# First attention: weights loaded as 16 rows and turned on TensorE, two key chunks written straight into the score operand, mask fill on GpSimd

### What does this kernel compute?

```python
# per core: x (2, 256, 128), ctx_1024 (2, 1601, 128), mask (2, 256, 1601); 16 heads, d_k = 8
def attention_0(query, key, value, mask, Wq, bq, Wk, bk, Wv, bv, Wo, bo):
    Q = einsum('bsd,hdk->bhsk', query, Wq) + bq
    K = einsum('bsd,hdk->bhsk', key, Wk) + bk
    V = einsum('bsd,hdk->bhsk', value, Wv) + bv
    scores = einsum('bhqk,bhsk->bhqs', Q, K) / 8
    scores = where(mask == 0, -1e9, scores)
    soft = softmax(scores, axis=2)                  # over the queries
    out = einsum('bhqs,bhsv->bhqv', soft, V)
    return concat_heads(out) @ Wo.T + bo

x = x + attention_0(layernorm(x), ctx, ctx, mask, ...)
x = x + moe_0(layernorm(x), ...)
x = x + attention_1(layernorm(x), ctx, mask_1, ...)
x = x + moe_1(layernorm(x), ...)
```

### What does the change do?

The three weight tensors are read as 16 rows of 1,024 numbers into unused softmax buffers; TensorE turns them with eight 16-row transposes each into score banks, and ScalarE writes them in place, the 4 heads of group 0 first and fourfold for k and q. The biases come as rows and are turned too. For group 0 of the first entry, key chunks 0 and 1 are projected with fourfold weights (job `kd`): ScalarE writes the high part into all of `k_op`, VectorE the remainder into rows 32 to 63 and 96 to 127, and no DMA places them; chunks 0 and 1 are projected a second time at units 5 and 8 for groups 1 to 3. The mask fill goes from VectorE to GpSimd. The order of loads, jobs and warming matmuls shifts.

```diff
-    K0_PLACED = tuple((c,) for c in range(NC))
-
-
-    lead_in = [("ctxT", 0, 0), ("bias",), ("k", 0, 0), ("q", 0, 0), ("mask", 0, 0), ("ctxT", 0, 1)]
+    K0_DIRECT = (0, 1)
+    K0_PLACED = tuple((c,) for c in range(len(K0_DIRECT), NC))
+
+
+    lead_in = [("ctxT", 0, 0), ("kd", 0, 0), ("q", 0, 0), ("mask", 0, 0), ("ctxT", 0, 1)]
     at = {u: [] for u in range(UNITS)}
 
     def place(job, b, u):
         at[b * U + u].append(job)
 
-    for u, job in ((0, ("k", 0, 1)), (1, ("mask", 0, 1)), (2, ("v", 0, 0)), (3, ("ctxT", 0, 2)), (4, ("v", 0, 1)),
-                   (5, ("k", 0, 2)), (6, ("mask", 0, 2)), (6, ("ctxT", 0, 3)), (7, ("k", 0, 3)), (8, ("q", 0, 1)),
-                   (9, ("v", 0, 2)), (10, ("mask", 0, 3)), (11, ("v", 0, 3))):
+    for u, job in ((0, ("kd", 0, 1)), (1, ("mask", 0, 1)), (2, ("v", 0, 0)), (2, ("ctxT", 0, 2)), (3, ("k", 0, 2)),
+                   (4, ("v", 0, 1)), (5, ("ctxT", 0, 3)), (5, ("k", 0, 0)), (6, ("mask", 0, 2)), (7, ("k", 0, 3)),
+                   (8, ("k", 0, 1)), (9, ("v", 0, 2)), (9, ("q", 0, 1)), (10, ("mask", 0, 3)), (11, ("v", 0, 3))):
         place(job, 0, u)
     for g in range(2, G):
         place(("q", 0, g), 0, NT * g - 6)
     hi_by = {"act": [j for j in order if j[0] in "qk" and early(j)],
              "dve": [j for j in order if j[0] in "qk" and not early(j)]}
 
-    fill_at = {0: (0, 1), 3: (0, 2), 6: (0, 3)}
-    fill_at |= {NT + 17 + 2 * c: (1, c) for c in range(NC)}
+    fill_at = {1: (0, 2), 4: (0, 3)}
+    fill_at |= {NT + 15 + 2 * c: (1, c) for c in range(NC)}
     CTX_DMAS = 2 if SK % P else 1
 
     with ExitStack() as ctx:
...
+        bk_in = sb("bk_in", [1, P])
         bq_rows = sb("bq_rows", [G, CP, W])
-        bq_cols = sb("bq_cols", [P, G])
+        bk_rows = sb("bk_rows", [1, CP, W])
+        bias_cols = sb("bias_cols", [P, G + 2])
+        bq_cols, bk_rep, bk_col = bias_cols[:, 0:G], bias_cols[:, G:G + 1], bias_cols[:, G + 1:G + 2]
+        wk_rows = sb("wk_rows", [D, CP, W])
...
+        w_stage = [x[0:H, :, :].rearrange("h a b -> h (a b)") for x in e[2:5]]
+        w_turned = [x[:, :, :].rearrange("p h q -> p (h q)")[:, 0:P] for x in score[0:3]]
+        bias_turned = score[3][:, :, :].rearrange("p h q -> p (h q)")[:, 0:G + 2]
...
+            def load_w(i, w):
+                sp.dma_start(w_stage[i], w.rearrange("h d k -> h (d k)")).then_inc(s_w_in[i], 16)
+
             sp.dma_start(sh.resid[:, :, :], a["x"].rearrange("b (q p) d -> p (b q) d", p=P)).then_inc(s_x, 16)
+            load_w(1, Wk)
+            load_w(0, Wq)
             load_ctx(0)
-            with nc.allow_non_contiguous_dma(reason="narrow weights, once"):
-                sp.dma_start(w_in[:, 1, :, :], Wk.rearrange("h d k -> d h k")).then_inc(s_wk, 16)
-                sp.dma_start(w_in[:, 0, :, :], Wq.rearrange("h d k -> d h k")).then_inc(s_wq, 16)
-                sp.dma_start(bq_in[:, :], bq.rearrange("(g h) k -> g (h k)", g=G)).then_inc(s_b, 16)
-                sp.dma_start(bk_col[:, :], bk.rearrange("h (k o) -> (h k) o", o=1)).then_inc(s_b, 16)
+            sp.dma_start(bq_in[:, :], bq.rearrange("(g h) k -> g (h k)", g=G)).then_inc(s_b, 16)
+            sp.dma_start(bk_in[:, :], bk.rearrange("(o h) k -> o (h k)", o=1)).then_inc(s_b, 16)
             load_mask(0, slice(0, BANK), s_mask_head)
             load_ctx_rest(0)
-            with nc.allow_non_contiguous_dma(reason="narrow weights, once"):
-                sp.dma_start(w_in[:, 2, :, :], Wv.rearrange("h d k -> d h k")).then_inc(s_wv, 16)
-                sp.dma_start(bv_all[:, :], bv.rearrange("(o h) k -> o (h k)", o=1).to_broadcast([P, P])).then_inc(s_wv, 16)
+            load_w(2, Wv)
             load_mask(0, slice(BANK, SK), s_mask)
+            sp.dma_start(bv_all[:, :], bv.rearrange("(o h) k -> o (h k)", o=1).to_broadcast([P, P])).then_inc(s_bv, 16)
...
+            wait_emptied(sp, ("k", 0, 1))
             for g in range(1, G):
                 place_k(0, g, 0, SK, s_k[g])
...
             pool.wait_ge(s_id, 2)
             nc.gpsimd.tensor_scalar(sh.ident_bf[:, :], sh.ident[:, :], 1.0, 1.0, ALU.mult, ALU.mult).then_inc(s_id, 1)
 
+            def fill_chunk(b, c):
+
+                s0, r = CH[c]
+                pool.wait_ge(*((s_mask, 16 * (b + 1)) if c else (s_mask_head, 16 * (b + 1))))
+                if b and c == 0:
+
+                    pool.wait_ge(s_filled, jobs.filled(("mask", b - 1, NC - 1)))
+                nc.gpsimd.tensor_scalar(fill[:, :, s0:s0 + r], mask_i[:, :, s0:s0 + r], 0.0, MASK_FILL,
+                                        ALU.is_equal, ALU.mult).then_inc(s_fill, 1)
+
             pool.wait_ge(s_b, 32)
+            nc.gpsimd.tensor_scalar(bk_rows[:, :, :], bk_in[:, 0:W].unsqueeze(1).to_broadcast([1, CP, W]), 1.0, 1.0,
+                                    ALU.mult, ALU.mult).then_inc(s_b_rows, 1)
             nc.gpsimd.tensor_scalar(bq_rows[:, :, :], bq_in[:, :].unsqueeze(1).to_broadcast([G, CP, W]), 0.125, 1.0,
-                                    ALU.mult, ALU.mult).then_inc(s_bq, 1)
-            pool.wait_ge(s_wq, 16)
-            for g in range(G):
-                src = w_in[:, 0, g * HG:(g + 1) * HG, :].rearrange("d h k -> d (h k)")
-                nc.gpsimd.tensor_scalar(wq_rows[:, g, :, :], src.unsqueeze(1).to_broadcast([D, CP, W]), 0.125, 1.0,
-                                        ALU.mult, ALU.mult).then_inc(s_wq_rows, 1)
+                                    ALU.mult, ALU.mult).then_inc(s_b_rows, 1)
             for x in vn:
                 nc.gpsimd.memset(x[:, :, :], 0.0).then_inc(s_zero, 1)
             nc.gpsimd.memset(wo_wide[:, :, :, :], 0.0).then_inc(s_wide, 1)
...
                     preparations += split_w1(pair, src, k)
             assert len(preparations) <= U
 
+            fill_chunk(0, 0)
             pool.wait_ge(s_const, 1)
             place_q(("q", 0, 0))
+            fill_chunk(0, 1)
+            pool.wait_ge(s_w[0], 1)
+            for g in range(1, G):
+                src = w_in[:, 0, g * HG:(g + 1) * HG, :].rearrange("d h k -> d (h k)")
+                nc.gpsimd.tensor_scalar(wq_rows[:, g, :, :], src.unsqueeze(1).to_broadcast([D, CP, W]), 0.125, 1.0,
+                                        ALU.mult, ALU.mult).then_inc(s_wq_rows, 1)
             pool.wait_ge(s_zero, SLOTS)
             for n in range(UNITS):
                 b, u = divmod(n, U)
                 scaled_v(n)
+                if n in fill_at:
+                    fill_chunk(*fill_at[n])
                 for job in at[n + 1] if n + 1 < UNITS else []:
                     if job[0] == "q":
                         place_q(job)
...
-                    pe.wait_ge(s_wq_rows, G)
+                    pe.wait_ge(*((s_wq_rows, g) if g else (s_wq_first, 1)))
                     pe.wait_ge(ln.s_out, 1)
                     mm = nc.tensor.matmul(bk_[:, 0:SQ], wq_rows[:, g, :, :].rearrange("d c w -> d (c w)"),
                                           sh.xnT[:, b * SQ:(b + 1) * SQ], start=True, stop=True)
-                elif j[0] == "bias":
-                    pe.wait_ge(s_bq, 1)
-                    mm = nc.tensor.transpose(bk_[:, 0:G], bq_rows[:, :, :].rearrange("g c w -> g (c w)"), sh.ident[0:G, 0:G])
+                elif j[0] == "kd":
+                    _, b, c = j
+                    s0, r = CH[c]
+                    wait_emptied(pe, ("ctxT", b, c))
+                    pe.wait_ge(s_wk_first, 1)
+                    mm = nc.tensor.matmul(bk_[:, 0:r], wk_rows[:, :, :].rearrange("d c w -> d (c w)"),
+                                          ctxT[b][:, s0:s0 + r], start=True, stop=True)
                 elif j[0] == "k":
                     _, b, c = j
                     s0, r = CH[c]
...
                     _, b, c = j
                     wait_emptied(pe, ("ctxT", b, c))
-                    pe.wait_ge(s_wv, 32)
...
                 s0, r = KT[t]
                 if t == 0:
                     pe.wait_ge(s_qop, HG * (q_jobs.index(("q", b, g)) + 1))
-                if b == g == 0 and t in [4 * chunks[0] for chunks in K0_PLACED]:
+                if b == g == 0 and t in [4 * c for c in K0_DIRECT]:
+                    pe.wait_ge(s_kd, t // 4 + 1)
+                    wait_emptied(pe, ("kd", 0, t // 4))
+                elif b == g == 0 and t in [4 * chunks[0] for chunks in K0_PLACED]:
                     pe.wait_ge(s_k0[[4 * chunks[0] for chunks in K0_PLACED].index(t)], 16 * CP)
                 elif t == 0:
                     pe.wait_ge(s_k[g], 16 * CP * (b + 1 if g else 1))
...
 
             pe.wait_ge(s_id, 3)
             keep_warm(nc, attn_acc[:, 0, 0:P], sh.ident_bf[:, :], sh.ident_bf[:, :], 20)
+            def turn_w(i):
+
+                pe.wait_ge(s_w_in[i], 16)
+                rows = w_stage[i].rearrange("h (d k) -> h k d", k=DK)
+                for k in range(DK):
+                    mm = nc.tensor.transpose(w_turned[i][:, k * H:(k + 1) * H], rows[:, k, :], sh.ident[0:H, 0:H])
+                mm.then_inc(s_w_turned[i], 1)
+
```

(106 more changed lines are left out.)

### What does the profiler show before the change?

The page is one execution under the profiler, slowest core; times in us unless marked ns, Lnnn a source line. Parts: engine busy times, 40 slices in busy tenths (PEclk is TensorE's granted clock), DMA queues, the critical chain, the costliest instruction groups (busy, mean ns, idle before and its releaser), DMA issues. The chain is left out here.

```text
span 657.1 us, 15436 instructions; the slowest of 8 cores (652.4 to 657.1 us)
## 1 busy us (share of the span) xinstructions
PE 605.0 (92%) x5582; PEld 359.3 (55%) x5582; DVE 454.6 (69%) x1084; ACT 457.5 (70%) x1302; POOL 292.8 (45%) x437
## 2 busy tenths in 40 slices
PE   5679999999999969689999999999999999999877
PEld 3334322452222336256777777677777777777635
DVE  3378999889888763576776667675766676676355
ACT  2279999899999955365666767575666676776434
POOL 2102214233545500246465655657667667644224
PEclk9599999999999999989999999999999999999979
DMA  6225830000000000100000001000000000000000
GB/s 110 83 63 125 265 86 18 1 2 2 1 1 1 1 1 1 37 1 1 2 1 1 2 1 34 1 2 1 1 2 1 22 21 1 2 2 1 1 1 17
DMA packets 25729, 15.21 MB, mean 23 GB/s; under 512 B 14387, under 2 KB 23477, under 8 KB 25526
## 3 DMA queue, kind: packets, MB, share of 16 engines
q1 hardware_dynamic: 25654, 14.22, 8.6%
HBM read 10.67 MB, written 0.26 MB: 17 GB/s over the span
## 5 line engine op out<-in xcount | busy, mean ns | idle before, releaser
L791 ACT ACTIVATE a_e<-a_score,a_neg_max 128x256 f32<-128x256 f32 (+1 forms) x416 | 189.8, 617 | 17.6 <-DVE a_neg_max L886 17.5
L1677 DVE TENSOR_SCALAR_CACHE_REDUCE a_e<-a_score,mask_fill 128x577 f32<-128x577 f32 (+1 forms) x128 | 131.7, 1048 | 46.6 <-PE a_score L1460 46.6
L886 DVE TENSOR_REDUCE a_neg_max<-a_score 128x2 f32<-128x512 f32 (+1 forms) x208 | 136.9, 683 | 35.4 <-PE a_score L688 34.2
L1621 POOL TENSOR_SCALAR a_e<-a_e,a_recip 128x1601 f32<-128x1601 f32 x64 | 102.0, 1604 | 125.2 <-DVE a_recip L1689 125.2
L791 ACT ACTIVATION_READ_ACCUMULATOR a_e<-a_score,a_neg_max 128x1 f32 (+1 forms) x416 | 132.0, 351 | 0.0
L1524 ACT ACTIVATE a_eT<-a_bank 128x512 f32<-128x512 f32 (+1 forms) x160 | 77.6, 534 | 43.9 <-PE a_bank L1425 43.8
L1531 ACT ACTIVATE a_e<-a_e,a_least 128x1601 f32<-128x1601 f32 x64 | 103.6, 1622 | 1.6 <-DVE a_least L1684 1.6
L1425 PE MATMUL a_bank<-ident,a_e 128*128 128x128 f32 (+1 forms) x832 | 99.4, 276 | 2.8 <-POOL a_e L1621 2.8
L1437 PE MATMUL a_bank<-a_eT,v 128*64 128x128 f32 (+1 forms) x1664 | 98.0, 275 | 0.7 <-DVE a_eT L1653 0.7
L1437 PEld LDWEIGHTS a_bank<-a_eT,v 128*64 128x64 f32 (+1 forms) x1664 | 90.2, 137 | 13.8 <-issue 12.7
L1425 PEld LDWEIGHTS a_bank<-ident,a_e 128*128 128x128 f32 (+1 forms) x832 | 89.6, 140 | 7.1 <-issue 3.1
(11 more groups left out here) (219 smaller groups left out, 662.7 us busy)
## 6 DMA issues: line engine op xcount, KB each, us to landing
a_k_op<-a_k_parts SPq DMA_DIRECT2D x28, 100.1 KB, 2.2
a_mask_i<-in_mask_BxSxS_ik SPq DMA_DIRECT2D x2, 1089.0 KB, 9.3
a_mask_i<-in_mask_BxSxS_ik SPq DMA_DIRECT2D x2, 512.0 KB, 7.6
a_ctx_rows<-in_ctx SPq DMA_DIRECT2D x2, 512.0 KB
a_wkv_in<-in_L_xattn_Wkv SPq DMA_DIRECT2D x1, 1024.0 KB
a_ctx_rows<-in_ctx SPq DMA_DIRECT2D x2, 256.0 KB, 3.1
a_wq_in<-in_L_xattn_Wq SPq DMA_DIRECT2D x1, 512.0 KB
a_w_e_in<-in_L_ffn_ew SPq DMA_DIRECT2D x1, 512.0 KB
```

Of the source, the lines that this page charges most:

```text
L791: ex = nc.scalar.activation(e[n % SLOTS][0:r, i, :], score[w % SCORES][0:r, i % 2, :], ACT.Exp, bias=neg_max[n % SLOTS][0:r, i:i + 1], acc ...
L886: nc.vector.tensor_reduce(neg_max[n % SLOTS][0:r, w % 2 * 2:w % 2 * 2 + 2], score[w % SCORES][0:r, :, :], AX.X, ALU.max, negate=True).then ...
L1621: nc.gpsimd.tensor_scalar(x, x, recip[u % SLOTS][:, 0:1], 1.0, ALU.mult, ALU.mult).then_inc(s_norm, 1)
L1677: nc.vector.tensor_scalar(e[u % SLOTS][:, w], taken(i, half), sh.mask_fill[:, b * QT + q:b * QT + q + 1], None, ALU.add, ALU.min, accum_ou ...
```

### What were the times without the change?

| | us |
|---|---|
| three runs | 658.85 median (657.45 to 659.51) |
| the profiled execution | 658.92, span of its slowest core 657.1 (the cores: 652.4 to 657.1) |
| ScalarE busy over the span | 457.5 (70%) |
| TensorE busy | 605.0 (92%) |
| VectorE busy | 454.6 (69%) |
| GpSimd busy | 292.8 (45%) |

### Faster or slower?

Change in run time: +0.65%.

The changed kernel takes 662.45 us (median of 4 runs, 662.26 to 663.33) against 658.28 us before (median of 4 runs, 657.45 to 659.51): ratio 1.0065, 95% interval 1.0044 to 1.0085, so 0.65% slower where 650 us had been forecast. The profiled execution's slowest core spans 660.8 us.

The account below looks back on a forecast made before the run. ScalarE was taken to pace the attention, so an earlier start counts to the end: 10.4 us gained at the third unit minus 1.4 us of evictions gives 9.0, and 658.85 - 9.0 = 649.85, or 650 us, range 645 to 655.

Parts of the forecast that it names:

- The third unit starts near 21 instead of 31.45: Opening of the first attention: mask chunk 1 turns near 20, so the third unit starts 10.4 us earlier.
- first score: Opening: the first score matmul, behind the rest of the context and the Wv rows, estimated at 15 us instead of 25.51.
- The rest of the mask: Opening loads: 1,089 KB, issued near 6 to 8 us behind fuller queues, in at about 18.
- the sum: Whole kernel: 10.4 us from the earlier third unit minus 1.4 us of evictions, 9.0 us carried to the end.
- Fill on GpSimd is about 1 us: Mask fill in the opening: about 1 us on GpSimd, from another row's 1,601 columns in 1,604 ns.
- VectorE loses its fills, which is off the path: Attention units: VectorE loses its 0.70 us fills, counted as no gain since ScalarE paces.
- The rival that GpSimd's fills hold up v, and that the key rows of groups 1 to 3 come late: Attention: GpSimd's v scaling and late key placing wait the early start away, 660 us; chance of any slower outcome 0.03.
- Two more evictions, 1.4 us: Units of the first entry: key chunks 0 and 1 projected again for groups 1 to 3, two 0.69 us ScalarE evictions.

### Why was the prediction wrong?

**The main cause of the slower kernel.** It is the mask fills of the second batch entry on GpSimd. With those four alone put back on VectorE, at their old units, the changed kernel took 656.15 us, 0.34% below before, instead of 662.45 us; with nothing but the fills moved to GpSimd (to the units where the changed kernel has them) the old kernel took 663.63 us instead of 658.91. A fill of 1,024 columns takes 3.63 us there. Three of them, one in every second unit (starts 4.2 us apart, with 0.44 us of v scaling between them), leave GpSimd no gap, and the third is followed by a q placement of 1.85 us (GpSimd writes the queries of the next group into the score operand). The scaling of v for the next value matmuls then starts 5.0 us after its reciprocal is ready (0.8 us in the old kernel), TensorE waits 2.9 us for it, and scores, maxima and exponentials stop behind it: units 36 to 38 take 7.5 us instead of 3.8. On half of the cores TensorE's granted clock then fell, on two to 0.50 (1.2 GHz) in 104 to 108 us after 1.1 us of work in 4, and the next four units took up to 9.2 instead of 7.2 us. These four cores are also the ones that ended last (658.0 to 660.8 us, the others 655.1 to 655.5), though at most 2.0 us of that was lost there. With the same four fills on GpSimd, but three units apart and ahead of the q placements, the kernel took 658.66 us: 3.8 of the 6.3 us come from where the fills stand in the queue, and not from GpSimd's load.

**"The third unit starts near 21 instead of 31.45."** Nearly right. TensorE reached it at 22.14, after a first score at 17.25 (forecast 15). The rows of Wv were in at 14.93; behind them stood 2.3 us of TensorE's own work, the turning of these rows and of context chunk 1 and the warming matmuls. The rest of the mask was in at 17.51 (forecast 18). But the sum counted the gain on TensorE (9.3 us) and then carried it on as a gain for ScalarE, which had 7.5 us at unit 1 and 6.8 us at unit 2. Part of the difference is new work on VectorE: the remainder of the second direct key chunk takes 1.54 us there, and unit 2's maximum, which ScalarE waits for, comes only behind it.

**"Fill on GpSimd is about 1 us."** This is the first step that failed, a term that was mis-sized: 3.63 us (3.71 us from its start to that of the next operation), against 0.69 us on VectorE. It was carried over from an f32 row with one multiply (1,601 columns in 1,604 ns), but this one reads int32, compares and writes bf16. Another row of the old kernel's trace, the q placement (256 f16 columns in 0.46 us, 1.8 ns a column), would have warned that GpSimd's rate is no constant. The Trainium skill, "GPSIMD Engine Reference", section 4.1 Engine selection, calls one-input elementwise work on GpSimd "roughly line-rate". The f32 row agrees with that, the mask fill does not: 3.63 us is 5.3 times VectorE's time, and here the measurement decides. Which part of it (int32 input, comparison, bf16 output) is slow was not tried.

**"VectorE loses its fills, which is off the path."** In the steady part that is so: units 24 to 36 take 22.3 us with the fills on either engine. But the sum weighed only the engine that gives the work away and put the load on GpSimd at nothing. The rival that GpSimd's fills hold up v, and that the key rows of groups 1 to 3 come late, was named, at 660 us, with a chance of 0.03 for any slower outcome. Its first half is what happened. Its second half did not: in the trace no score matmul of the changed kernel waits more than 0.1 us for copied key rows, on any core.

**"Two more evictions, 1.4 us."** The second step that failed. The sum charged the two repeated projections of key chunks 0 and 1 with ScalarE's time alone. The lead of 7.5 us fell to 1.6 us by unit 13, since units 1 to 13 took 34.2 us instead of 28.3: 5.9 us, not 1.4. ScalarE's own work in them grew by only 1.9 us on core 2 (25.92 against 24.06 us); the rest is waiting. With the second entry's fills on VectorE, the second projections left out as well (groups 1 to 3 then read zeros there) and the jobs back at their old units, these units took 28.6 us and the kernel 650.21 us, so the forecast's number comes out only where neither loss exists. ScalarE does not pace these units as it does the steady stretch (19.62 of 20 us busy), which was taken as the measure. What holds them up is a ring: two PSUM banks for all jobs, and VectorE empties a job's bank only behind the next unit's two maxima. A unit with two jobs followed by one with a job makes TensorE wait for a bank (1.55, 1.49 and 1.55 us in the changed kernel, once 1.55 us in the old one), the next scores come late, and ScalarE runs dry. The old kernel with its own jobs merely paired in this way took 662.25 us instead of 658.82. How the 5.9 us divide between the two added projections and the pairing was not measured in the changed kernel; pairing alone, in the old one, cost 2.0 us on the median core and 3.7 us on the two where the clock fell as well.

**The fills in the opening.** These are better off on GpSimd, which has little else to do there: with all fills on VectorE the changed kernel took 658.48 us, 2.3 us more than with only the second entry's on VectorE, as a 0.69 us fill lengthened the wait for a bank from 1.55 to 2.15 us and on six cores the matmuls behind it ran at the low clock level. So here VectorE's fills were on the path, and moving them was a gain that the sum did not have.

**The sum again**, on the median core to unit 42: -7.5 (start) + 5.9 (units 1 to 13) + 3.7 (units 36 to 38) + 0.9 (units 38 to 42) = 3.0 us, against 115.2 - 112.3 = 2.9 us in the traces; the end-to-end difference is 4.2 us (2.9 to 5.6 by the interval), and where the last 1.3 us come from was not followed.

### What carries over to other kernels?

Before moving an operation to an idle engine, take its duration there from a row of the same operation and types, and look at what stands next in that engine's queue: 45% busy on average did not help where three fills and a q placement stood almost without a gap. The delays behind the first two fills were absorbed; the one behind a fill and a q placement together was not. An early start is worth only what the stretch behind it can keep; find out what paces that stretch itself, not the steady part. When jobs share a few buffers, count jobs per unit: the old kernel's 13 jobs cost 3.4 us more once pairs of them stood in one unit with a job in the next.

### What did the runs show of the hardware?

A 128x1024 fill from int32 to bf16 with a compare and a multiply took 3.63 to 3.66 us on GpSimd wherever it stood, in all runs that had it there, and 0.68 to 0.70 us on VectorE, apart from the first fill of the opening, which on some cores of the old kernel and its variant with paired jobs took up to 1.78 us.

TensorE's clock fell after a short gap, and not on every core. Core 1 of the changed kernel in the stretches shown above for core 2:

```profile
100.00:104.00 4.00, 1.09 (x12) 0.19 (x10) 0.70 (x2) 1.76 (x8) 3.26 (x6) 1.00 0.00 0
104.00:108.00 4.00, 3.22 (x26) 1.31 (x26) 3.94 (x10) 2.70 (x12) 3.14 (x8) 1.00 0.00 0
```

Busy for 1.09 us it kept 1.00, where core 2, busy for 1.08 us, was granted 0.86 and then 0.50. The Trainium skill, "TensorE: Matmul & The Clock Gate", section What's actually happening, says that "the default state is throttled, and activity releases the throttle"; core 2 agrees, with 0.50 right after the gap and, in the steady stretch from 60 to 80 us, 1.00 at 20.00 of 20 us busy, while core 1 shows that a gap of the same size can pass without a throttled stretch. For a metric that takes the slowest of 8 cores, a gap that costs only half of them their clock still costs the kernel.
